# Attention stage: the order of work on GpSimd and VectorE within one tile step

### What does this kernel compute?

```python
x_norm = rmsnorm(x, ln_w); latent = silu(x_norm @ w_comp)
q, k, v = split(latent @ w_qkv)                 # heads of 16
q = rope(rmsnorm(q, qn_w)); k = rope(rmsnorm(k, kn_w))
q_f = elu(q) + 1; k_f = elu(k) + 1
kv_states = cumsum(k_f (x) v * gate * dt / (df + 1e-8)) * df
z_states = cumsum(k_f * dt / (df + 1e-8)) * df
out = (q_f . kv_states) / clip(q_f . z_states, 1e-5)
out = rmsnorm(out, memn_w)
x = x + out @ w_proj * silu(latent @ w_outgate)
```

### What does the change do?

Only the order of operations in the lists of GpSimd and VectorE changes; every operation, its shape and its waits stay. GpSimd forms oms and orn of tile(3) first in the step, then the two additions of tile(4), then the key scale and the norm rn of tile(0). VectorE takes the low half of op right behind mask 0, then the first rotation product t1, the sums ssum of tile(0), the second product, mask 1, and only then the two rotation sums rot; vaug stands ahead of fpad; the addition to state, which opened the next step, stands ahead of den.

```diff
--- before.py
+++ after.py
@@ -949,12 +949,6 @@
                                pattern=[[0, HB], [2 * DH, 4], [0, DV]], channel_multiplier=-1).then_inc(s.a_zero, 1)
 
             def step(tile):
-                if tile(4):
-
-                    n, b, i = tile(4)
-                    pool.wait_ge(s.a_upd, done(n))
-                    xr = row(v.x1buf, n)
-                    pool.tensor_tensor(xr, xr, upd[:], ALU.add).then_inc(s.a_x1, 1)
                 if tile(3):
 
                     n, b, i = tile(3)
@@ -963,6 +957,18 @@
                     pool.wait_ge(s.a_oms, done(n))
                     pool.wait_ge(s.a_ohi, done(n) - 1)
                     pool.tensor_tensor(orn[:], oms[:], v.neghalf[:, 0:1], ALU.pow).then_inc(s.a_orn, 1)
+                if tile(4):
+
+                    n, b, i = tile(4)
+                    pool.wait_ge(s.a_upd, done(n))
+                    xr = row(v.x1buf, n)
+                    pool.tensor_tensor(xr, xr, upd[:], ALU.add).then_inc(s.a_x1, 1)
+                if tile(4):
+
+                    n, b, i = tile(4)
+                    wait_alone(pool, s.a_x1, done(n))
+                    hr = row(v.hbuf, n)
+                    pool.tensor_tensor(hr, hr, row(v.x1buf, n), ALU.add).then_inc(s.a_hx, 1)
                 if tile(0):
 
                     n, b, i = tile(0)
@@ -975,12 +981,6 @@
                     pool.wait_ge(s.a_ms, done(n))
                     pool.wait_ge(s.a_qn, done(n) - 1)
                     pool.tensor_tensor(rn[:], ms[:], v.neghalf[:, 0:NQ], ALU.pow).then_inc(s.a_rn, 1)
-                if tile(4):
-
-                    n, b, i = tile(4)
-                    wait_alone(pool, s.a_x1, done(n))
-                    hr = row(v.hbuf, n)
-                    pool.tensor_tensor(hr, hr, row(v.x1buf, n), ALU.add).then_inc(s.a_hx, 1)
 
             pipeline(pool, step)
 
@@ -1155,14 +1155,10 @@
                                       v.causal.rearrange("p (o n) -> p o n", o=1).broadcast_to([P, HB, P]),
                                       ALU.mult).then_inc(s.a_mask, 1)
 
+            def table(i, k):
+                return v.rope[:, k, :, bass.ds(i, 1), :].broadcast_to([P, 2, H, DH])
+
             def step(tile):
-                if tile(3):
-                    n, b, i = tile(3)
-
-                    dve.wait_ge(s.a_past, done(n))
-                    kept = state[:, b, :, 0:DV]
-                    dve.tensor_tensor(kept, kept, stmp[:].rearrange("p (h d) -> p h d", d=DV),
-                                      ALU.add).then_inc(s.a_state, 1)
                 if tile(2):
                     n, b, i = tile(2)
                     dve.wait_ge(s.a_supd, done(n))
@@ -1188,14 +1184,29 @@
                 if tile(2):
                     n, b, i = tile(2)
                     mask(n, 0)
+                if tile(3):
+                    n, b, i = tile(3)
+                    dve.wait_ge(s.a_ohi, done(n))
+                    dve.scalar_tensor_tensor(op[:, 1, :], on[:], orn[:, 0:1], op[:, 0, :],
+                                             ALU.mult, ALU.subtract).then_inc(s.a_olo, 1)
                 if tile(1):
                     n, b, i = tile(1)
                     dve.wait_ge(s.a_qn, done(n))
 
-                    def table(k):
-                        return v.rope[:, k, :, bass.ds(i, 1), :].broadcast_to([P, 2, H, DH])
-                    dve.tensor_tensor(t1[:], qn[:], table(0), ALU.mult).then_inc(s.a_t1, 1)
-                    dve.tensor_tensor(qn[:], qn[:], table(1), ALU.mult).then_inc(s.a_t2, 1)
+                    dve.tensor_tensor(t1[:], qn[:], table(i, 0), ALU.mult).then_inc(s.a_t1, 1)
+                if tile(0):
+                    n, b, i = tile(0)
+                    dve.wait_ge(s.a_sq, done(n))
+                    dve.wait_ge(s.a_ms, done(n) - 1)
+                    dve.tensor_reduce(ssum[:], sq[:].rearrange("p (h d) -> p h d", d=DH),
+                                      AX.X, ALU.add).then_inc(s.a_sum, 1)
+                if tile(1):
+                    n, b, i = tile(1)
+                    dve.tensor_tensor(qn[:], qn[:], table(i, 1), ALU.mult).then_inc(s.a_t2, 1)
+                if tile(2):
+                    mask(tile(2)[0], 1)
+                if tile(1):
+                    n, b, i = tile(1)
                     dve.wait_ge(s.a_t1, done(n))
                     dve.wait_ge(s.a_t2, done(n))
                     a = t1[:].rearrange("p a h d -> p (a h) d")
@@ -1206,17 +1217,11 @@
                                              ALU.add, ALU.add).then_inc(s.a_rot, 1)
                 if tile(0):
                     n, b, i = tile(0)
-                    dve.wait_ge(s.a_sq, done(n))
-                    dve.wait_ge(s.a_ms, done(n) - 1)
-                    dve.tensor_reduce(ssum[:], sq[:].rearrange("p (h d) -> p h d", d=DH),
-                                      AX.X, ALU.add).then_inc(s.a_sum, 1)
-                if tile(3):
-                    n, b, i = tile(3)
-                    dve.wait_ge(s.a_ohi, done(n))
-                    dve.scalar_tensor_tensor(op[:, 1, :], on[:], orn[:, 0:1], op[:, 0, :],
-                                             ALU.mult, ALU.subtract).then_inc(s.a_olo, 1)
-                if tile(2):
-                    mask(tile(2)[0], 1)
+                    dve.wait_ge(s.a_vo, done(n))
+                    dve.wait_ge(s.a_o, done(n) - NB)
+                    dve.tensor_tensor(vaug[:, b, :, 0:DH], VO[:, 0:D].rearrange("p (h d) -> p h d", d=DH),
+                                      v.gates[:, bass.ds(n, 1), :].rearrange("p o (h u) -> p (o h) u", u=1)
+                                      .broadcast_to([P, H, DH]), ALU.mult).then_inc(s.a_vaug, 1)
                 if tile(1):
                     n, b, i = tile(1)
                     dve.wait_ge(s.a_rot, done(n, 2, 1))
@@ -1225,18 +1230,18 @@
                     dve.scalar_tensor_tensor(fpad[:, b % 2, :, 0:DH], ex[:].rearrange("p (h d) -> p h d", d=DH), 1.0,
                                              rot[:], ALU.min, ALU.max).then_inc(s.a_fp, 1)
                 if tile(0):
-                    n, b, i = tile(0)
-                    dve.wait_ge(s.a_vo, done(n))
-                    dve.wait_ge(s.a_o, done(n) - NB)
-                    dve.tensor_tensor(vaug[:, b, :, 0:DH], VO[:, 0:D].rearrange("p (h d) -> p h d", d=DH),
-                                      v.gates[:, bass.ds(n, 1), :].rearrange("p o (h u) -> p (o h) u", u=1)
-                                      .broadcast_to([P, H, DH]), ALU.mult).then_inc(s.a_vaug, 1)
-                if tile(0):
 
                     n, b, i = tile(0)
                     dve.wait_ge(s.a_tanh, done(n))
                     dve.scalar_tensor_tensor(og[:, b], og[:, b], 1.0, VO[:, D:2 * D],
                                              ALU.add, ALU.mult).then_inc(s.a_og, 1)
+                if tile(2):
+                    n, b, i = tile(2)
+
+                    dve.wait_ge(s.a_past, done(n))
+                    kept = state[:, b, :, 0:DV]
+                    dve.tensor_tensor(kept, kept, stmp[:].rearrange("p (h d) -> p h d", d=DV),
+                                      ALU.add).then_inc(s.a_state, 1)
                 if tile(2):
                     n, b, i = tile(2)
                     dve.wait_ge(s.a_outT, done(n))
```

### Where does the old version spend its time?

How to read it: one execution, slowest core, us unless ns; L and a number is a source line. 1 busy time by engine, 2 the same in 40 slices (tenths; PEclk the granted TensorE clock), 3 DMA queues, 4 the chain that set the end, 5 groups by cost and what they waited for, 6 DMA issues and landing times. The chain is left out here.

```text
span 1014.8 us, 25383 instructions
## 1 busy us (share of the span) xinstructions
PE 820.1 (81%) x7323; PEld 585.3 (58%) x7323; DVE 741.5 (73%) x2381; ACT 585.6 (58%) x1327; POOL 682.9 (67%) x928
## 2 busy tenths in 40 slices
PE   2998448888888988749889883689999999999762
PEld 1565337777777777625655552556666666666541
DVE  4599748888888888635788776677876776777872
ACT  2487724444444444356656643377777777777881
POOL 6688057777777777420477767547788777777795
PEclk9999859999999999959999995799999999999995
DMA  8971000000000000010122325445454555541772
GB/s 149 274 190 32 2 1 2 1 2 2 2 2 1 3 2 2 1 48 22 64 104 89 125 110 150 153 90 107 109 104 113 118 115 115 115 96 41 215 215 69
DMA packets 130969, 80.09 MB, mean 79 GB/s; under 512 B 87386, under 2 KB 124854, under 8 KB 130838
## 3 DMA queue, kind: packets, MB, share of 16 engines
q1 hardware_dynamic: 118490, 51.84, 20.9%
q0 software_dynamic: 11488, 26.56, 9.3%
q10 hardware_dynamic: 860, 0.08, 0.1%
HBM read 26.92 MB, written 32.83 MB: 59 GB/s over the span
## 5 line engine op out<-in xcount | busy, mean ns | idle before, releaser
L2095 PE MATMUL bank<-W,hT 128*128 (+1 forms) x1278 | 134.9, 251 | 27.6 <-ACT hT L2147 11.0
L2095 PEld LDWEIGHTS bank<-W,hT 128*128 128x128 f16 x1278 | 100.1, 99 | 75.4 <-issue 37.4
L2347 DVE BATCH_NORM_STATS2 est<-h 128x6 f32<-128x384 f32 x142 | 79.3, 558 | 79.4 <-ACT h L2139 77.4
L2004 POOL DMA_INDIRECT y_tok<-y,dest_i x110 | 119.6, 1087 | 23.3 <-issue 20.6
L977 POOL TENSOR_TENSOR rn<-ms,neghalf 128x24 f32<-128x24 f32 x32 | 133.4, 4168 | 2.7
L2082 PE MATMUL bank<-W,exT 128*128 (+1 forms) x590 | 120.4, 336 | 7.1 <-issue 4.0
L1315 POOL DMA_INDIRECT x_rows<-xp,slot_i x96 | 96.3, 1003 | 33.9 <-issue 26.4
L2139 ACT ACTIVATE h<-bank 128x384 f32<-128x384 f32 x142 | 69.5, 489 | 48.8 <-PE bank L2082 47.4
L2000 POOL TENSOR_TENSOR ers<-eva,neghalf 128x1 f32<-128x1 f32 x142 | 83.3, 586 | 11.9 <-POOL eva L1992 0.2
L2147 ACT ACTIVATE hT<-bank 128x384 f16<-128x384 f16 x142 | 69.5, 489 | 37.3 <-PE bank L2115 32.4
L1496 PE MATMUL bank<-xnT,w 96*128 96x512 f16 x384 | 87.9, 388 | 2.0 <-ACT xnT L1469 2.0
(11 more groups left out here) (322 smaller groups left out, 1971.4 us busy)
## 6 DMA issues: line engine op xcount, KB each, us to landing
x1buf<-y_tok SPq DMA_DIRECT2D x32, 288.0 KB, 3.8
x_rows<-xp SPq DMA_DIRECT2D x8, 512.0 KB, 2.9
W<-in_L_ffn_fc_w SPq DMA_DIRECT2D x14, 288.0 KB, 6.0
out<-hbuf SPq DMA_DIRECT2D x32, 96.0 KB, 2.2
W<-in_L_ffn_fc_w SPq DMA_DIRECT2D x14, 192.0 KB, 5.3
W<-in_L_ffn_fc_w SPq DMA_DIRECT2D x28, 96.0 KB, 5.5
x_rows<-zero SPq DMA_DIRECT2D x16, 128.0 KB
exT<-x_rows SPq DMA_TRANSPOSE x118
```

The costliest lines, as they stand in the source:

```text
L2004: pool.indirect_dma_start(v.y_tok, bass.IndirectOffsetOnAxis(ap=dest_i[:, k:k + 1], axis=0), y[:, k % 4, :], None).then_inc(e_out[k % 4], 16)
L2095: mm = pe.matmul(YP[m][:, 0:D], hT[:, m, a, c * P:(c + 1) * P], w[:, b, c, :], start=(j == 0 and c == 0), stop=(j == 2 and c == FK - 1))
L2347: dve.bn_stats(st[:, m, :], h[:, m, :]).then_inc(s.e_st, 1)
```

### What were the times without the change?

| what | value |
|---|---|
| median time | 1019.05 us |
| profiled execution, its own time | 1016.75 us |
| its span | 1014.8 us |
| TensorE busy, share of the span | 820.1 us, 81% |
| VectorE busy | 741.5 us, 73% |
| GpSimd busy | 682.9 us, 67% |
| ScalarE busy | 585.6 us, 58% |
| 32 starts of orn (L965), first and last | 158.1 and 431.6 us |
| granted TensorE clock, 210 to 410 us | 1.00 |

### What was expected?

The prediction took the loop to go round between engines, none full: the late exponential lengthens each step by about 0.2 us, 6 us over 30 steps, giving 1025 us, 8 times in 10 between 1019 and 1030.

### Faster or slower?

New time over old: 1.0159, so slower.

The changed kernel takes 1034.3 us (median, 1033.43 to 1036.12) against 1019.04 us: the ratio is 1.0159, 95% interval 1.0134 to 1.0184. It is slower by 15.3 us.

A forecast was written before the change was run, and what follows sets the result against it.

The forecast's parts named there:

- the step goes round through outT: Loop of 32 steps of about 8.8 us: no engine full; from outT, TensorE's work fills the step to next mask 0.
- TensorE's wait for the low half (0.87 us): TensorE, before turning op: the change removes this wait, so the product of att and vaug could end some 0.8 us sooner.
- a late exponential: ScalarE's queue: exponential some 1.6 us later, then oT, tanh, outT; outT at 5.6 instead of 5.39, step about 0.2 us longer.
- the prediction's sum: VectorE's new chain before the rotation sums: exponential aex starts 4.4 instead of 2.77 us after mask 0.
- The step that failed: VectorE's new chain: the low half of op, ahead of the rotation sums, costs 0.33 us net of overlap.
- The strongest other side, 1007 us: ScalarE's queue: outT closely follows the earlier product, keeping 0.4 us in each of 30 steps; chance of faster 0.15.

### Why the time was missed although the direction held

The forecast was 1025 us; the changed kernel took 1034.3. The main cause of the measured outcome, 15.3 us slower, is that ScalarE's copy outT, at which the loop closes, became late: it starts 5.91 us after the first mask of a step (mask 0) instead of 5.39. The changed VectorE list puts the rotation sums behind the low half of op (the float16 remainder of the normed output), the sums of squares ssum and the second mask (mask 1); the exponential that reads the rotation sums starts 4.70 us after mask 0 instead of 2.77, and ScalarE's own order keeps the copy oT, the tanh and outT behind it. With oT alone put ahead of the exponential in the changed kernel, it took 1019.71 us, as before the change (1019.61 us beside it). The second cause feeds the first: the low half of op doubled, from 0.41 to 0.81 us, since GpSimd's addition to hbuf started with it, and that pushed mask 1, the rotation sums and the exponential further back. With that addition alone moved to the end of GpSimd's step the kernel took 1025.95 us; with both repairs, the move of the addition and oT ahead of the exponential, 1010.49 us.

- **That the step goes round through outT** was right. In six kernels (before, changed, and four variants) the time from outT to the next mask 0 is 3.40 to 3.42 us, and the step follows outT's start to within 0.02 us. In the changed kernel TensorE's projection, which waits for oT, ends within about 0.1 us of outT, so there oT was nearly as late; with oT moved forward TensorE waited for outT alone, and the 3.41 us stayed.
- **That TensorE's wait for the low half (0.87 us) would go** was right. It was worth nothing in the changed kernel, since TensorE then waited 0.87 us for oT. A gain came only with both repairs, which took the step to 8.57 us against 8.80 before.
- **That a late exponential would hold ScalarE's queue and add about 0.2 us to a step** was right: with GpSimd's addition moved back, so that the low half kept its 0.41 us, the exponential started 4.44 us after mask 0 (the prediction's sum was 4.4), outT at 5.65 (5.6), and the step grew by 0.26 us to 9.06; that kernel's 1025.95 us is about the 1025 us that were forecast.
- **The step that failed** is the price of the low half in its new place, put at 0.33 us net of overlap. It was read where no addition of GpSimd ran beside the low half, and the move of GpSimd's addition to hbuf had no term at all. The new list sets that addition behind the norm orn and the first addition, so that it starts at 302.72, with the low half at 302.71. The low half then took 0.81 us, and the next operation started 0.74 us after it. The term was too small by 0.41 us; about 0.13 of it came back, as ssum no longer waited for the squares. The net of 0.26 to 0.27 us in a step is, in 30 steps, the 8 us between 1025.95 and 1034.3. The earlier orn was not what cost: with orn early and the addition alone moved back, the low half took 0.41 us.
- **The range of 1019 to 1030 us** held no term for a change in the duration of an operation, only for places in a list and waits, so it ended below 1034.3. With the missing 8 us the sum would have come to about 1033 us.
- **The strongest other side, 1007 us**, named an outT that follows the earlier product closely because the exponential starts well before mask 1 ends. That did not come. The kernel with both repairs, at 1010.49 us, comes near that size by another way, so the nearness is in part chance: there the exponential still starts 4.43 us after mask 0, 0.63 us after mask 1's end, and what brought outT forward is that oT no longer stood between the two and that the low half was short.

The kernel before held a sign of the failed step. Below, in its usual step GpSimd stands idle when the low half starts (302.60), and only forms ms beside its end. In one step near the loop's end, where no rn came between, its addition to hbuf met VectorE's second rotation product (L1198):

```profile
302.85 0.23 POOL L974 TENSOR_SCALAR ms<-ssum 128x24 f32<-128x24 f32 x1 [1.76 <-DVE ssum L1211]
...
415.21 0.75 POOL L983 TENSOR_TENSOR hbuf<-hbuf,x1buf 128x192 f32<-128x192 f32 x1
415.42 0.95 DVE L1198 TENSOR_TENSOR qn<-qn,rope 128x384 f32<-128x384 f32 x1
```

That product took 0.95 us there and 0.55 or 0.56 us in the other 31 tiles.

The low half reads two SBUF tensors, on and op. The Trainium skill, page "GPSIMD Engine Reference", section "Key points", says that GpSimd shares its SBUF interfaces with VectorE and that this means contention with VectorE instructions that have two SBUF inputs. This case's trace agrees for the two instructions here: 0.81 us together with the addition, 0.41 us alone. It does not agree for every overlap: VectorE's addition to state, two SBUF inputs as well, took 0.37 us at 308.10 in the middle of GpSimd's 4.17 us power rn, and 0.37 and 0.36 us in the two last tiles (437.62 and 444.11), where GpSimd ran nothing beside it.

Left open: what made TensorE's clock fall in six steps of the kernel that had mask 1 put back behind the rotation sums (1039.04 us). In the first of them TensorE was busy for 0.88 of the 2 us from 210 to 212 us, at a granted clock of 1.00, and had 0.52 in the 2 us after that. But TensorE stood for 1.1 us at this place in each of its steps, also in those at full clock.

### What carries over to other kernels?

When an operation is moved forward, list what stands behind it in every queue that it feeds: here the exponential came later by 1.9 us, and three operations (oT, the tanh and outT) queued behind it in the list of an engine that was busy for only 56% of the span. Then lay the new timeline of GpSimd and VectorE side by side: an operation's old duration is sure only if what ran beside it stays the same, as the low half's 0.41 and 0.81 us show. A wait that a change removes can be worth nothing until the next one on the loop is gone too. To find where a loop closes, look for the operation from whose start to the next step the time stays the same in every variant: here it was outT, with 3.40 to 3.42 us.

### What did the hardware show that was not expected?

- Two elementwise operations on 192 elements a partition, VectorE's low half and GpSimd's addition to hbuf, did not share the loss evenly. Started within 0.01 us of each other, VectorE's took 0.81 instead of 0.41 us and GpSimd's its usual 0.59. With VectorE's 0.18 us ahead, it took 0.42 us and GpSimd's 0.68, but VectorE's next operation, a product of two SBUF tensors, took 0.94 instead of 0.55 us. Either way VectorE lost about 0.4 us, as it did in the one step of the kernel before where a product met the addition (0.95 instead of 0.55 us).
- With mask 1 put back behind the rotation sums, TensorE waited 1.11 us instead of 0.34 us for mask 1, and six steps had a mean granted clock of 0.84. Each was about 1.37 us longer than its neighbours: 8.2 us in all, more than the 0.11 us that the order saved in each of the other steps.
